# The inverse norms of the mixing branch as a power on GpSimd, and filling transposes in the turns of five quads too

## What was changed

The power -0.5 of the squared sums is taken by one GpSimd instruction ahead of the first gather of turn 72, and VectorE's three instructions become one. Turn 72 stands by itself in GpSimd's program for that. The filling transposes are done in all turns of the filled kinds, so after each of the five quads of turns 31, 39, ..., 95 as well.

```diff
+        power = sb("power", [P, 1])
...
+        NORMS = sum(n for _, n, _ in sides[:[kind for kind, _, _ in sides].index("first rest")])
...
-            def turn(i, shift, special, n):
+            def inverse_norms():
+
+                pool.wait_ge(s_mread, TWOS + 2)
+                nc.gpsimd.tensor_tensor(sumsq[:], sumsq[:], power[:].to_broadcast([P, T]), ALU.pow).then_inc(s_msq, 1)
+
+            def turn(i, shift, special, n, norms=False):
                 for p, u in enumerate(slots(special)):
                     if u < n:
                         released(i, u, quad(i, shift, special, False, p).number)
+                        if norms and p == 0:
+                            inverse_norms()
                         gather(u)
...
-            for first, end, shift, special in parted(0, TURNS - 2):
-                if special:
-                    turn(first, shift, special, U)
+            for first, end, shift, special in (*parted(0, NORMS), *parted(NORMS, NORMS + 1),
+                                               *parted(NORMS + 1, TURNS - 2)):
+                if end - first == 1:
+                    turn(first, shift, special, U, first == NORMS)
...
                 elif kind == "first rest" and u == 0:
                     act.wait_ge(s_mread, TWOS + 2)
                     load_base(0)
-                    nc.scalar.activation(sumsq[:], sumsq[:], ACT.Sqrt).then_inc(s_msq, 1)
...
                     if u == 1 and kind == "first rest":
                         dve.wait_ge(s_msq, 1)
-                        then(V.tensor_scalar(sumsq[:], sumsq[:], 1e-12, None, ALU.max))
-                        then(V.reciprocal(sumsq[:], sumsq[:]))
-                        then(V.tensor_scalar(sumsq[:], sumsq[:], float(D) ** 0.5, None, ALU.mult))
+                        then(V.tensor_scalar(sumsq[:], sumsq[:], 1e12, float(D) ** 0.5, ALU.min, ALU.mult))
...
+            V.memset(power[:], -0.5)
...
-                    if ahead(last, p, 3) and kind in FILLED and not special:
+                    if ahead(last, p, 3) and kind in FILLED:
                         keep_clock(q)
```

## The program it belongs to

```python
def _L0_gnn_ref(x, edge_index, W, att_src, att_dst, bias, gamma, beta):
    ...
    logits = jax.nn.leaky_relu(a_src[src] + a_dst[dst], NEG_SLOPE)
    ex = jnp.exp(logits - seg_max[dst])
    denom = jax.ops.segment_sum(ex, dst, num_segments=n)
    alpha = ex / denom[dst]
    msgs = xl[src] * alpha[:, :, None]
    out = jax.ops.segment_sum(msgs, dst, num_segments=n).reshape(n, H * C) + bias
    ...

def rmsnorm(x, g):                       # in _L0_mix_ref
    n = jnp.linalg.norm(x, axis=-1, keepdims=True)
    return x / jnp.maximum(n, 1e-12) * g * x.shape[-1] ** 0.5
...
out = rmsnorm(out @ w_out + b_out, g_out)
return out + x
```

## The kernel as it stood

| | |
|---|---|
| median of 3 runs | 2491.85 us (2487.42 to 2495.40) |
| profiled execution | 2488.48 us |
| its span | 2486.7 us |
| mean granted TensorE clock | 0.940 |
| PE busy | 2229.0 us (90%) |
| DVE busy | 1793.3 us (72%) |
| POOL busy | 1663.8 us (67%) |
| ACT busy | 1501.7 us (60%) |
| gathers of the edge phase | the first at 86.6 us, the last at 2056.5 us |

### One profiled run, no edit

One profiled execution on the slowest core, in us unless ns is written; L12 is line 12 of the kernel. 1 busy time (PEld: TensorE's weight loads), 2 busy tenths in 40 slices (PEclk: granted clock), 3 DMA queues, 4 the chain that ended last, 5 costly groups with the idle time before them and its releaser, 6 DMA issues. The chain is left out here.

```text
span 2486.7 us, 66195 instructions
## 1 busy us (share of the span) xinstructions
PE 2229.0 (90%) x12257; PEld 1762.4 (71%) x12258; DVE 1793.3 (72%) x5261; ACT 1501.7 (60%) x4517; POOL 1663.8 (67%) x1813
## 2 busy tenths in 40 slices
PE   6799999999999999999999999989999993589998
PEld 5666767767677777677776777666666662579997
DVE  8676777767778787776766766778777778756665
ACT  5656676667656665566666666666566662255553
POOL 6677777777777777777777777677777775432220
PEclk9899999999999998899999999899999996589999
DMA  7444444444444444434444443444444440010001
GB/s 205 120 115 123 122 127 122 124 124 123 113 112 110 111 109 110 110 106 110 111 110 110 111 111 108 118 124 122 122 122 124 121 120 16 5 39 16 30 16 44
DMA packets 123161, 254.80 MB, mean 102 GB/s; under 512 B 32168, under 2 KB 72390, under 8 KB 122950
## 3 DMA queue, kind: packets, MB, share of 16 engines
q0 software_dynamic: 75200, 211.53, 31.2%
q1 hardware_dynamic: 34190, 27.98, 3.9%
q10 hardware_dynamic: 13560, 13.07, 1.7%
HBM read 239.44 MB, written 13.01 MB: 102 GB/s over the span
## 5 line engine op out<-in xcount | busy, mean ns | idle before, releaser
L856 POOL DMA_INDIRECT ed_rows<-xl_dram,ed_idx x1564 | 1480.9, 947 | 498.8 <-issue 414.1
L1385 PE MATMUL bank<-ed_rows,ed_hot 128*128 128x264 f32 x3224 | 1014.8, 430 | 114.1 <-DVE acc L1192 110.1
L1192 DVE TENSOR_TENSOR acc<-acc,bank 128x264 f32 x1612 | 689.3, 428 | 235.2 <-issue 124.7
L1385 PEld LDWEIGHTS bank<-ed_rows,ed_hot 128*128 128x128 f32 x3224 | 544.9, 198 | 328.4 <-DVE acc L1192 190.4
L1186 DVE TENSOR_TENSOR ed_rows<-ed_rows,bank 128x512 f32<-128x512 f32 (+1 forms) x806 | 543.8, 675 | 181.1 <-issue 99.7
L973 ACT COPY ed_hotT<-bank 128x512 f32<-128x512 f32 x403 | 235.9, 585 | 663.8 <-PE bank L1356 662.9
L1374 PEld LDWEIGHTS bank<-node_logit,ed_hotT 128*128 128x128 f32 x3224 | 454.7, 193 | 187.9 <-issue 163.0
L1374 PE MATMUL bank<-node_logit,ed_hotT 128*128 x3224 | 499.2, 269 | 26.5 <-issue 11.1
L986 ACT ACTIVATE ed_apart<-iota_row,dst_loc 128x128 f32<-128x128 f32 x1612 | 515.2, 394 | 3.6
L1356 PE MATMUL bank<-ident,ed_hot 128*128 128x128 f32 x1612 | 262.8, 289 | 8.6 <-ACT ed_hot L990 8.5
L1356 PEld LDWEIGHTS bank<-ident,ed_hot 128*128 128x128 f32 x1612 | 215.0, 150 | 69.6 <-ACT ed_hot L990 19.4
(11 more groups left out here) (270 smaller groups left out, 1921.0 us busy)
## 6 DMA issues: line engine op xcount, KB each, us to landing
ed_rows<-xl_dram SPq DMA_DIRECT2D x3072, 1.0 KB
ed_rows<-xl_dram,ed_idx POOLq DMA_INDIRECT x1564
ed_key_exp<-in_x ACTq DMA_DIRECT2D x47, 256.0 KB
xl_dram<-acc SPq DMA_DIRECT2D x6, 924.0 KB
out<-ex_res SPq DMA_DIRECT2D x6, 896.0 KB
fr_xin<-in_x SPq DMA_DIRECT2D x5, 896.0 KB, 7.5
ex_w_in<-in_L_ffn_W SPq DMA_DIRECT2D x2, 512.0 KB, 4.1
ex_res<-in_L_ffn_W SPq DMA_DIRECT2D x2, 512.0 KB, 6.5
```

The source lines that it names most:

```text
L856: nc.gpsimd.indirect_dma_start(out=rows[:, m, :], out_offset=None, in_=xl_dram, in_offset=bass.IndirectOffsetOnAxis(ap=idx[:, m:m + 1], ax ...
L1192: V.tensor_tensor(into, into, bank[m % 2][:, 0:ROW], ALU.add).then_inc(s_added, 1)
L1385: nc.tensor.matmul(bank[m % 2][:, 0:ROW], hot[:, q.ring % U, m, :], rows_of(q)[:, row, :], start=True, stop=True).then_inc(s_sum, 1)
```

## Forecast, written ahead of the run

GpSimd's gathers were taken to bound the edge phase; 4.5 us back, 2.0 paid for the power and 0 from the filling gave about 2.5 us less than the median, 2489.3 us, range 2481 to 2498.

## On the chip

Change in run time: +0.23%.

| | before | after |
|---|---|---|
| median | 2491.89 us (2486.24 to 2499.00, 18 runs) | 2497.26 us (2493.92 to 2501.45, 18 runs) |
| profiled execution, its span | 2488.48 us, 2486.7 us | 2497.53 us, 2495.6 us |
| mean granted TensorE clock | 0.940 | 0.943 |
| first and last gather of the edge phase | 86.6 and 2056.5 us | 88.1 and 2065.3 us |

The change makes the kernel slower: the ratio is 1.0023, with a 95% interval of 1.0015 to 1.0031, which is 5.4 us on the medians. Both traces need 430 us from the last gather to the end, so the difference lies in the edge phase.

A forecast was written before the change was run, and what follows sets the result against it.

The forecast's parts named there:

- That GpSimd's gathers bound the edge phase: Edge phase: 1564 gathers at 1.27 us each fill 1971 us; savings elsewhere count only where that engine holds GpSimd back.
- That taking the square root and its two table loads off ScalarE gives back 4 to 5 us at turn 72: Turn 72: without two 1.28 us loads, most of 5.6 us of gather pace returns; 4.5 us in the sum.
- That the power takes 1 to 4 us: GpSimd, 49 elements a partition: no row prices it; delays the gathers by just its length, 2.0 us in the sum.
- the fall of the clock: 20 us from 1560, turn 72: granted clock 0.66; its loss was included in the 4 to 5 us expected back.
- That the filling is worth nothing either way: Transposes in nine five-quad turns, 3 us each on TensorE, which does not bound: zero, give or take 3 us.
- The strongest way to the other side: Filled five-quad turns make GpSimd wait about 1 us in each of nine, and the power takes 5 us: near 2501 us.

## Afterwards

### Why the prediction had the wrong sign

I forecast 2489.3 us, 2.5 us less than before, in a range of 2481 to 2498. It became 2497.26 us, 5.4 us slower. That this lies inside the range is owed to the range's width and not to the sum, which pointed the other way. The main cause is the power on GpSimd: its one instruction takes 8.22 us on the engine whose gathers bound the edge phase. With nothing altered but a multiplication of the same operands in its place (0.27 us, the inverse root left out) the kernel is 0.2% faster than before (interval of the ratio 0.9966 to 0.9993), where with the power it is 0.23% slower (1.0015 to 1.0031) and, measured again, 0.48% slower (1.0029 to 1.0067). On one chip and without the added filling, power and multiplication lie 16.3 us apart (2499.74 and 2483.46 us); with the filling, the power taken by two instructions and the multiplication lie 16.3 us apart on another (2499.02 and 2482.70 us, the latter with a power of one column ahead of all gathers).

**That GpSimd's gathers bound the edge phase: right.** The power makes a hole of 8.1 us between two gathers, and it is never made up: between the power and the multiplication, both without the added filling, the last gather comes at 2065.6 us instead of 2048.7, 16.9 us later, though the first comes at 87.0 and 87.2 us; from there to the end both need 430 us. One reading in this step was loose. I took 1.27 us for each gather, which has the waits in it; undisturbed they start 1.25 us apart, and the 1970 us from the first to the last (not 1971) are 1563 such intervals and about 15 us of holes.

**That taking the square root and its two table loads off ScalarE gives back 4 to 5 us at turn 72: borne out, the size loosely.** Without them and with the multiplication in place of the power, the gathers of turns 72 to 74 lose 0.0 to 1.2 us instead of 5.4, and the kernel takes 4.5 to 4.6 us less (2483.3 and 2483.5 against 2487.9, by the intervals of the ratios from 1 to 8.5 us less). Against the kernel with the filling alone, whose gathers lose only 2.7 us there, it is 2.7 us less (2486.07 and 2483.34 us), which the spread of the runs does not tell from nothing. These kernels also leave out the square root (0.24 us) and two of VectorE's instructions (0.47 and 0.19 us); the loads' share was not measured by itself. The wait of before that the prediction's rows did not show is the second one:

```profile
1574.96 0.94 POOL L856 DMA_INDIRECT ed_rows<-xl_dram,ed_idx  x1 [3.58 <-PE bank L1385]
```

In the trace with the multiplication and without the filling TensorE's wait behind the first norms is 0.46 us and the granted clock stays at 0.91, where before it was 0.66. The Trainium skill (ScalarE: Activation LUTs, What ACT_TABLE_LOAD costs) gives 1283 ns for a table load and 1380 ns more for a drain with it. The load is 1.28 us in the traces and agrees; the drain does not show. The copy ahead of the first load ended at 1554.29 us, the load began at 1554.31 and the square root at 1555.61:

```profile
1553.71 0.58 ACT L973 COPY ed_hotT<-bank 128x512 f32<-128x512 f32 x1 [1.13 <-PE bank L1356]
...
1554.31 1.28 ACT L952 ACT_TABLE_LOAD   x1
1555.61 0.24 ACT L952 ACTIVATE ed_sumsq<-ed_sumsq 128x49 f32<-128x49 f32 x1
```

The measurement decides: a load took 1.28 us and nothing more.

**That the power takes 1 to 4 us: the step that failed.** I had no row for it and took 2.0 us into the sum, and it is 8.22. The size is work per column: 25 and 24 columns took 4.38 and 4.16 us, one column 0.60 to 0.84 us, so about 0.16 us for each further column of 128 partitions ((8.22 - 0.60) / 48). With 8 us in place of 2 the sum (4.5 back, 8 paid) would have been 3.5 us slower than before, the way the time went. A rival was a cost of first use: the Trainium skill (GPSIMD Engine Reference, Instruction dispatch) tells of about 6 us at the first call of a freshly loaded kernel. By that rule the first of the two halves would have taken 7 us and the second 1; they took 4.38 and 4.16, so it is not at work here.

**What I had left out of the power's price.** I said that it delays the gathers by just its length. It also holds VectorE, which waits 7.16 us for the result in the midst of its queue, and TensorE behind it, for 7.33 us. The granted clock from 1560 to 1580 us is then 0.51, and GpSimd loses another 1.6 us waiting for the slow TensorE. So the change trades TensorE's idle time of 1.67 us for a longer one, and the fall of the clock that it should have spared comes all the same: 9.8 us of holes in turns 72 to 74, where there were 5.4. This second loss of 1.6 to 1.7 us stands in the three traces of a long power with the filling and not in the one without it, where the clock was 0.74; why was not tested.

**A second, smaller cost, seen in the traces but not explained.** In each of the five traces of a kernel with a power at turn 72 the gathers on one side of it lie 1257 to 1261 ns apart; in the five others it is 1250 or 1251 ns on both sides. It is not the length of the power: with a power of one column, 0.60 us, the gathers ahead of it are at 1258 ns, and that kernel is 0.18% slower than before (1.0006 to 1.0031). It is not something that a power leaves behind: one ahead of all gathers leaves them at 1251 ns, and in two kernels the slow side is that ahead of the power. In the whole change the slow side is the shorter one, 396 gathers, 3 to 4 us. Each kernel has one trace behind this (the whole change two), so that it holds in their other executions is not shown. Which side it is went with the number of GpSimd instructions at turn 72 (one: behind; two: ahead), in five traces. What makes it was not found. The 1254 ns ahead of turn 72 in the first trace of the whole change, 3.5 us more, did not come again in the second.

**That the filling is worth nothing either way: right.** Alone it gives a ratio of 0.9993 (0.9982 to 1.0005), and beside the multiplication 2483.3 us with it and 2483.5 without. The strongest way to the other side that I named had two halves, five-quad turns that become too long for TensorE, and a power of 5 us. The first did not happen: with the filling alone the holes between gathers from 640 to 2050 us sum to 6.0 us, where they were 13.3 before. The second did, and larger.

What stays open: the power alone and the multiplication without the filling lie 16.3 us apart on one chip. The hole gives 8.1 us, the interval 396 x 8 ns = 3.2 us; the remaining 5 us are in the two traces as other holes (12.4 against 6.7 us), which differ from trace to trace in all kernels and are not traced to the power. By the intervals the power in two halves, slow over 1168 gathers, should take some 6 us more than the whole change, slow over 396; the ratios are 1.0043 and 1.0048, so the interval does not account for the times of whole kernels that closely. And the whole change lay 5.4 us over before at first and 10.5 us when measured again; what makes this difference is not known.

### What to carry to other kernels

An operation moved to another engine has to be priced on that engine, and where the engine bounds the stage its whole length is added to the time; if no row prices it, measure the operation by itself first, since a multiplication and a power of the same operands differed here by a factor of 30 (0.27 and 8.22 us). Ask also who waits for the result in its own queue: here VectorE and TensorE stood for 7 us and the low clock behind that cost GpSimd again. The gain sought was there (4.5 us without the added filling, 2.7 with it, from taking the square root and its table switch out of the chain at turn 72); it has to be looked for with an operation that is short wherever it is put.

### What the runs showed of the hardware

- A power on GpSimd (float32, 128 partitions) took 0.60 and 0.84 us for one column, 4.38 us for 25, 8.22 us for 49, 8.218 to 8.222 us in three traces; a multiplication of 49 columns took 0.27 us.
- GpSimd issues indirect gathers of 128 rows of 1056 bytes every 1.250 or 1.251 us, steadily over 1564 of them, unless something holds it back. Kernels with a power among the gathers had 1.258 us on one side of it (once 1.254 and 1.261), whatever the power's length; over 1168 gathers this comes to 8 to 9 us.
- With a switch of ScalarE's table the next function started 1.29 to 1.30 us after the load began, and the load began 0.01 to 0.02 us after the instruction ahead of it had ended, in two traces.
